# One load with a repeated source for the 64 last rows of w2, in a routed expert stage

**Trace summary.** The page is one execution under the profiler, slowest core; times in us unless marked ns, Lnnn a source line. Parts: engine busy times, 40 slices in busy tenths (PEclk is TensorE's granted clock), DMA queues, the critical chain, the costliest instruction groups (busy, mean ns, idle before and its releaser), DMA issues.

```text
span 2556.1 us, 61763 instructions
## 1 busy us (share of the span) xinstructions
PE 2252.4 (88%) x11800; PEld 1933.4 (76%) x11801; DVE 1459.7 (57%) x4810; ACT 1223.2 (48%) x2634; POOL 951.0 (37%) x1126
## 2 busy tenths in 40 slices
PE   7999899999989999982899889978999898988990
PEld 5887588888868888861788778867889787977980
DVE  4455567777767777763445444454444545455446
ACT  3343556666656666541344444444444444444443
POOL 1112025555535555554233333322334232423342
PEclk9999999999999999995999999989999899999995
DMA  3334113332333333335997777777777777877778
GB/s 116 91 112 118 58 34 126 107 126 104 129 124 122 117 116 121 108 115 184 252 250 164 150 154 139 137 169 150 144 145 136 163 149 154 141 157 157 137 127 288
DMA packets 164556, 357.25 MB, mean 140 GB/s; under 512 B 21136, under 2 KB 21136, under 8 KB 164368
## 3 DMA queue, kind: packets, MB, share of 16 engines
q0 software_dynamic: 60224, 144.21, 28.4%
q1 hardware_dynamic: 90832, 173.04, 22.8%
q10 hardware_dynamic: 13440, 39.33, 4.8%
HBM read 177.37 MB, written 179.14 MB: 139 GB/s over the span
## 4 chain that ended last, share of the span: by engine, by line
PE 28%; DMA 9%; issue 6%; DVE 4%; ACTq 2%; DVEq 2%; ACT 2%; POOL 1%; POOLq 0%; SPq 0%
DMA moe_sum<-X,aidx 8%; PE bank L438 5%; PE bank L439 5%; PE bank L440 5%; PE bank L429 3%; DVE WB L661 2%; PE bank L455 2%; PE bank L456 2%; PE bank L457 2%; PE bank L459 2%; PE bank L458 2%; PE bank L448 2%; ACTq L318 1%; DVEq L298 1%; ACT BIG L562 1%
## 5 line engine op out<-in xcount | busy, mean ns | idle before, releaser
L1415 POOL DMA_INDIRECT moe_sum<-X,aidx x274 | 426.6, 1557 | 878.0 <-issue 542.2
L438 PE MATMUL bank<-WB,XL 128*128 x1096 | 409.1, 373 | 120.9 <-DVE XL L673 120.5
L895 PE MATMUL bank<-WB,XH 128*128 128x512 f32 x1536 | 478.8, 393 | 0.0
L439 PE MATMUL bank<-WB,XH 128*128 x1096 | 383.4, 350 | 0.0
L440 PE MATMUL bank<-WB,XH 128*128 x1096 | 383.0, 349 | 0.0
L895 PEld LDWEIGHTS bank<-WB,XH 128*128 128x128 f32 x1536 | 290.7, 189 | 60.1 <-issue 0.5
L895 PE MATMUL bank<-WB,XL 128*128 128x512 f32 x768 | 316.3, 412 | 10.6 <-DVE XL L1202 10.6
L895 PE MATMUL bank<-WB,SH 128*128 128x512 f32 x1024 | 319.0, 393 | 0.0
L438 PEld LDWEIGHTS bank<-WB,XL 128*128 128x128 f32 x1096 | 218.6, 199 | 129.7 <-issue 129.6
L1481 POOL DMA_INDIRECT sorted_rows<-srow,pos x256 | 266.1, 1040 | 95.2 <-issue 95.2
L681 DVE SCALAR_TENSOR_TENSOR BIG<-BIG,bank x274 | 95.3, 348 | 345.2 <-ACT BIG L504 332.0
(11 more groups left out here) (202 smaller groups left out, 4220.1 us busy)
## 6 DMA issues: line engine op xcount, KB each, us to landing
BIG<-sorted_rows SPq DMA_DIRECT2D x275, 274.0 KB
X<-x_in SPq DMA_DIRECT2D x64, 256.0 KB, 2.8
RAW<-w_in ACTq DMA_DIRECT2D x15, 768.0 KB, 4.9
LATE<-w_in ACTq DMA_DIRECT2D x15, 768.0 KB, 4.6
sorted_rows<-BIG SPq DMA_DIRECT2D x33, 274.0 KB, 3.3
moe_sum<-LATE SPq DMA_DIRECT2D x34, 256.0 KB, 3.0
LATE<-x_in SPq DMA_DIRECT2D x32, 256.0 KB, 3.1
RAW<-wo_in SPq DMA_DIRECT2D x16, 512.0 KB, 3.5
```

Of the source, the lines that this page charges most:

```text
L438: nc.tensor.matmul(eu[s][:, 0:UP], XL[:, s, k, :], wh, start=k == 0, stop=False)
L439: nc.tensor.matmul(eu[s][:, 0:UP], XH[:, s, k, :], wh, start=False, stop=False)
L895: last = nc.tensor.matmul(ps, w, m, start=start and i == 0, stop=stop and i == len(terms) - 1)
L1415: nc.gpsimd.indirect_dma_start(acc_dram[:, :], bass.IndirectOffsetOnAxis(aidx[:, s:s + 1], 0), rows, None, compute_op=ALU.add).then_inc(s_ ...
```

**Timings so far.**

| what | value |
|---|---|
| time, median of 3 | 2560.15 us (2555.6 to 2566.59) |
| profiled execution, time / span | 2557.8 / 2556.1 us |
| PE busy (TensorE matmul) | 2252.4 us, 88% |
| DVE busy (VectorE) | 1459.7 us, 57% |
| ACT busy (ScalarE) | 1223.2 us, 48% |
| POOL busy (GpSimd) | 951.0 us, 37% |
| expert loads issued by ScalarE, L316 | 29 in the expert stage |
| the same, L318 | 58 in the expert stage |
| PE idle before L438, for DVE's XL (L673) | 120.5 us in 32 times |

**Task.**

```python
E, K, H, F = 32, 8, 512, 192
weights, idx = top_k(softmax(x @ wg.T), K)      # x: 4096 x 512
weights = weights / sum(weights)
for each expert e, on the rows routed to it:
    g, u = xs @ w1[e], xs @ v1[e]               # 512 x 192 each
    ys = (silu(g) * u) @ w2[e]                  # w2[e]: 192 x 512
    out[rows] += ys * weight
```

**Patch.** The two loads of the 64 rows, one for each half of the partitions, become one load whose source is repeated by a stride of zero. ScalarE's wait for the weights counts three loads of 16 in place of four.

```diff
-            for h in range(2):
-                eng.dma_start(to[h * 64:(h + 1) * 64, W13 + HID:RAW_N],
-                              w2_in[bass.ds(e, 1), P:FFN, :].rearrange("a p n -> p (a n)")).then_inc(s_ewr[i], 16)
+            eng.dma_start(to[:, W13 + HID:RAW_N], w2_in[bass.ds(e, 1), P:FFN, :].to_broadcast((2, FFN - P, HID))).then_inc(s_ewr[i], 16)
...
-                    act.wait_ge(s_ewr[i], (e - i) * 32 + 64)
+                    act.wait_ge(s_ewr[i], (e - i) * 24 + 48)
```

**Predicted.** TensorE bounds the expert stage within an expert, ScalarE's instruction stream between two. 22 boundaries times 0.6 to 0.8 us give 13 to 18 us off 2560, a little given back to the adds: 2546 us, range 2534 to 2562.

**Outcome.** The kernel now needs 1.5% more time.

The kernel with the one load takes 2598.18 us (median of 4, 2597.75 to 2601.34) against 2560.14 us for the kernel before: a ratio of 1.0149 with a 95% interval of 1.0126 to 1.0173, 38 us slower. The profiled execution has a span of 2596.4 us, against 2556.1.

The account below looks back on a forecast made before the run.

Parts of the forecast that it names:

- The stretch between two experts: Between experts, ScalarE's load issues delay its copies; one issue less saves 0.6 to 0.8 us at some 22 of 29 boundaries.
- The cost of the issue that stays: ScalarE's remaining load issue, now over 128 partitions, might cost 0.34 in place of 0.52 us, making the saving about 0.8 us.
- Nothing else of those loads matters: ScalarE's weight loads for expert e + 3: landing in about 5.5 us, wanted some 30 to 60 us later.
- The other side: Repeated source worsens issue or engine spread: half a microsecond lost per boundary, about 2573 us; slower by over 0.5% given 0.08.

**Why the prediction was wrong.**

The forecast was 2546 us, 14 us faster, with 8% for slower by over 0.5%; the kernel became 38 us slower.

**The main cause.** The outermost dimension of the repeated source is 2, and the load runs on 2 of the 16 DMA engines: of the 32 small closing packets of the two old loads 2 are left (ScalarE's queue falls from 13440 to 12540 packets in 30 experts). So it lands late: two engines alone moved 51 to 53 GB/s, at which its 256 KB take some 5 us by themselves (an estimate), and in the six places where the chain ran through such a load it came 11.7 to 14.4 us after its issue. With 2 blocks and no repeated address the kernel took 2597.33 us, with 16 blocks 2545.26 us, and with one block of 128 rows 2540.19 us, each beside 2557.56 us for the kernel before. The Trainium skill (DMA: Bandwidth & Descriptors, Rules for kernel authors) states this rule: an outermost dimension of size c below 16, as in a leading broadcast of c copies with a stride of zero, confines the whole transfer to at most c engines. The traces agree: 2 closing packets for the load with 2 blocks, 16 for that with 16. Of the 38 us about 10 are lost ahead of the expert stage and the rest behind six short experts.

**The stretch between two experts: right.** The prediction said that ScalarE's issues between two experts stand on the chain, and that one issue less is worth 0.6 to 0.8 us at some 22 of 29 boundaries, 13 to 18 us. One load of one block, issued in 0.34 us, brought 17.4 us; one of sixteen blocks, in 0.57 us, 12.3 us. The 22 came from a share rounded to 1%, which alone would allow 11 to all 29. A count bears it out: in the trace of before the old pair of issues is on the chain at 23 places, for 28.9 us.

**The cost of the issue that stays: wrong.** It was put at 0.34 us, as for the load of 128 partitions beside it, and at no more than the old 0.52 us. It measured 1.05 us, all that two old ones took. The number of partitions written was taken for what sets the cost; the way the source is cut sets it too. So the gain was nil, but this alone would have left the time as it was.

**"Nothing else of those loads matters": wrong.** The prediction said that they land in about 5.5 us and are wanted 30 to 60 us later. Both halves failed. The 5.5 us belonged to loads on 16 engines; the new one arrived 11.7 us or more after its issue where it could be timed. And the experts are not equal: six are over in 6 to 8 us. The trace of before had the signs. Four copies were released by a load and not by ScalarE's own issues, with no room to spare, and the last of them stood on the chain behind a load of 7.31 us. After the change six copies wait 6.4 to 9.1 us, and the six stretches behind them are 32 us longer in total. With the load issued one expert further ahead, into buffers of its own, the waits vanished and the loss fell from 38 to 19 us.

**The loads before the stage: left out.** Experts 0 and 1 are loaded by SyncE, and its next store took 11.62 us to issue instead of 0.63, which held up the page list and the start of the stage. With the change in these two loads alone the kernel took 2568.45 us beside 2558.37, 10.1 us more.

**The adds to the sum in HBM: the smaller part.** 19 us for late weights and 10 us for the start leave some 9 us. In the run with the load one expert further ahead, five stretches behind short experts stayed 2.1 to 2.8 us longer than before. In each of them the first add to the sum took 7.2 to 7.7 us, where four of them took 4.9 to 5.4 us before. Behind the last short expert, where that run issues no such load in the second group, the add took 5.22 us against 5.20 and nothing was lost. That fits adds held up on the two crowded DMA engines. The traces show the delay and where it falls; no run isolated it.

**The other side.** The way to a slower kernel that the prediction named was this one, a load spread over few DMA engines. It was given half a microsecond at every boundary, 2573 us, and too small a chance. It was also looked for in the wrong places: it struck by 4 to 7 us more from loads to copies at six boundaries, by 10 us once, ahead of the stage, and not at the ordinary boundaries.

**What to carry to other kernels.**

Two transfers joined into one are worth an issue only if the joined one is cut at least as finely: look at the outermost dimension of each access pattern, and keep it at a multiple of 16. Loads whose source was 16 blocks, or 64 or 128 rows in one block, ran on 16 engines here, and those of 2 blocks on 2. A repeated source with the copies outermost has a dimension of 2. When a load "has time", take the shortest interval between issue and use from the trace, not the usual one: with data-dependent sizes the short cases decide.

**What was not expected of the hardware.**

- The time that ScalarE takes to issue a load of 64 or 128 rows of 2 KB varies with its shape: 0.34 us for one block of 128 rows, 0.48 to 0.55 us for one block of 64, 0.57 us for 16 blocks of 8, and 1.05 us for 2 blocks of 64. SyncE issued that last one in 0.65 to 0.69 us.
- SyncE's issue of a later store blocked for 11.6 to 11.8 us behind two loads of 2 blocks in all four kernels that have them there. It took 0.56 us behind loads of one block, 0.98 us behind those of sixteen, and 0.63 us behind the pairs of the kernel before. What the issue waits for the trace does not show; loads of the same kind did not lengthen ScalarE's next issues, 6.2 us later, which stayed at 0.34 us.
- Two DMA engines working alone moved 51 to 53 GB/s, about 26 each, where all 16 moved up to 423, also about 26 each: an engine that is left alone does not get faster.
- Adds to the sum in HBM took 7.2 to 7.7 us just behind two groups of loads with a load on two engines in each, where they took 4.9 to 5.4 us before.
